# Token shift of a feed-forward's input: matmuls with a shift matrix, or copies by the DMA queue

## The diff under test

The two shift matmuls go. SyncE issues two copies from SBUF to SBUF into a new tile, `x1_late`: its first row is the last row of `x1_prev`, the other 127 rows are the first 127 rows of `x1`. VectorE reads `x1_late` in place of the PSUM bank. The shift matrix and its load go too.

```diff
+            def shift_x1(u, b):                                   # SyncE
+                k = 2 * u + b
+                sp.wait_ge(s["normed"], nth("normed", k - 2))
+                sp.wait_ge(s["x1_kept"], nth("x1_kept", k - 2))
+                sp.sem_inc(sp_gate, 1)
+                sp.dma_start(x1_late[b][0:1, :], x1_prev[b][P - 1:P, :]).then_inc(x1_late_in[b], 16)
+                sp.wait_ge(s["x1_added"], nth("x1_added", k))
+                sp.sem_inc(sp_gate, 1)
+                sp.dma_start(x1_late[b][1:P, :], x1[b][0:P - 1, P:D]).then_inc(x1_late_in[b], 16)
...
                 if mid[1] == 0 and real(mid):
                     load_band(mid[0])
+                C(shift_x1)
                 A(load_x)
...
                 if g == 0:                                         # TensorE, probs_T
-                    pe.wait_ge(s["normed"], nth("normed", k - 1))
                     pe.wait_ge(s["turn_T_kept"], nth("turn_T_kept", k, 0))
...
-            def shift_x1(u, b, after_turns):                      # TensorE
...
-                mm(p_bank[0][:, 0:P], shift[:, 0, :], x1[b][:, P:D], True, False)
-                mm(p_bank[0][:, 0:P], shift[:, 1, :], x1_prev[b][:, :], False, True).then_inc(s["shifted"], 1)
...
                 A(project, 1)
-                C(shift_x1, real(mid))
                 B(scores, 0)
...
             def shifted_stats(u, b):                               # VectorE
                 k = 2 * u + b
-                dve.wait_ge(s["shifted"], nth("shifted", k))
-                nc.vector.bn_stats(stats[:, 1, :], p_bank[0][:, 0:P]).then_inc(s["stats_ready"], 1)
+                dve.wait_ge(x1_late_in[b], 32 * (u + 1))
+                nc.vector.bn_stats(stats[:, 1, :], x1_late[b][:, :]).then_inc(s["stats_ready"], 1)
...
-                nc.vector.tensor_scalar(yn[:, P:D], p_bank[0][:, 0:P], mv[:, 0:1], rstd[:, :], ALU.subtract, ALU.mult)\
+                nc.vector.tensor_scalar(yn[:, P:D], x1_late[b][:, :], mv[:, 0:1], rstd[:, :], ALU.subtract, ALU.mult)\
                     .then_inc(s["normed"], 1)
...
             def keep_x1(u, b):                                     # GpSimd
                 k = 2 * u + b
-                pool.wait_ge(s["shifted"], nth("shifted", k))
+                pool.wait_ge(s["x1_added"], nth("x1_added", k))
+                pool.wait_ge(x1_late_in[b], 32 * u + 16)
```

More of the change, by code:

```diff
@@ L56, in tower_consts @@
     ident = np.eye(P, dtype=f32)
[L57 to L60, removed]
+    return ident, trig, band
 def mla_consts(T):
@@ L791, in mla_stage, with local_tower @@
             mla_output(nc, ident, o_all, emb, wo, h1_dram, tower_in)
-def local_tower(nc, ident_dram, trig_dram, band_dram, shift_dram, h_dram, scale_dram, wqkv_dram, wo_dram,
+def local_tower(nc, ident_dram, trig_dram, band_dram, h_dram, scale_dram, wqkv_dram, wo_dram,
                 lng_dram, lnb_dram, w1_dram, b1_dram, w2_dram, b2_dram):
@@ L836, in local_tower @@
         ident = sb("ident", [P, P])
-        shift = sb("shift", [P, 2, P])
         wqkv = sb("wqkv", [P, 2 * KC * QKV])
@@ L863, in local_tower @@
         x1_prev = [sb(f"x1_prev{b}", [P, P]) for b in range(NB)]
+        x1_late = [sb(f"x1_late{b}", [P, P]) for b in range(NB)]
         out_tile = [sb(f"out_tile{b}", [P, D]) for b in range(NB)]
@@ L896, in local_tower @@
         h_stored = [sem(f"h_stored{b}") for b in range(NB)]
+        x1_late_in = [sem(f"x1_late_in{b}") for b in range(NB)]
         v_back_in = [sem(f"v_back_in{b}") for b in range(NB)]
@@ L904, in local_tower @@
             probs_T_full=4, probs_kept=4, weighed=4, rec_ready=4, o_kept=4, oT_full=2, oT_kept=2,
-            projected=1, x1_added=1, shifted=1, stats_ready=2, mv_ready=1, ve_ready=1, rstd_ready=1, normed=1,
+            projected=1, x1_added=1, stats_ready=2, mv_ready=1, ve_ready=1, rstd_ready=1, normed=1,
             yT_full=1, yT_begun=1, yT_kept=1, expanded=4, hidden_kept=4, gelu_ready=2, ff_ready=2, ffT_full=2, fT_kept=2,
@@ L955, in _ @@
             sp.dma_start(ident[:, :], ident_dram).then_inc(const_in, 16)
-            sp.dma_start(shift[:, :, :], shift_dram.rearrange("a p q -> p a q")).then_inc(const_in, 16)
             sp.dma_start(scales[:, :, :, :].rearrange("p l a d -> p (l a d)"),
@@ L1099, in _ @@
                 sp.wait_ge(x_in[b], 16 * ITERS)
+                sp.wait_ge(x1_late_in[b], 32 * ITERS)
                 sp.wait_ge(h_stored[b], 16 * (ITERS + 1))
@@ L1223, in out_project @@
                 last.then_inc(s["projected"], 1)
-            def shift_x1(u, b, after_turns):
[L1226 to L1232, removed]
-                mm(p_bank[0][:, 0:P], shift[:, 0, :], x1[b][:, P:D], True, False)
-                mm(p_bank[0][:, 0:P], shift[:, 1, :], x1_prev[b][:, :], False, True).then_inc(s["shifted"], 1)
             def norm_T(u, b, after_turns):
@@ L1319, in slot @@
                 C(contract, real(front))
-            pe.wait_ge(const_in, 48)
+            pe.wait_ge(const_in, 32)
             pe.wait_ge(consts_set, 1)
@@ L1657, in slot @@
                     rotary(ahead[0])
-            pool.wait_ge(const_in, 48)
+            pool.wait_ge(const_in, 32)
             pool.wait_ge(consts_set, 1)
@@ L2622, in program @@
               a["mla_w_kvdec"], a["mla_w_q"], a["mla_w_o"], h1, h_versions[0, :, 1:T + 1, :])
-    local_tower(nc, a["ident"], a["trig"], a["band"], a["shift"], h_versions, a["qk_scale"], a["ffn_wqkv"],
+    local_tower(nc, a["ident"], a["trig"], a["band"], h_versions, a["qk_scale"], a["ffn_wqkv"],
                 a["ffn_wo"], a["ffn_ln_g"], a["ffn_ln_b"], a["ffn_w1"], a["ffn_b1"], a["ffn_w2"], a["ffn_b2"])
@@ L2642 @@
     D = L0_tok_embedding.shape[1]
-    ident, trig, band, shift = tower_consts(T // P)
+    ident, trig, band = tower_consts(T // P)
     rope, causal = mla_consts(T)
@@ L2646 @@
     a = dict(
-        ident=ident, trig=trig, band=band, shift=shift, rope=rope, causal=causal, spans=spans, after=after,
+        ident=ident, trig=trig, band=band, rope=rope, causal=causal, spans=spans, after=after,
         pairs=pairs,
```

## What the kernel has to compute

```python
def shift_tokens(t):
    a, s = jnp.split(t, 2, -1)
    s = jnp.pad(s, ((0, 0), (1, 0), (0, 0)))[:, :-1]
    return jnp.concatenate([a, s], -1)
...
def ffn_layer(x, g, bln, W1, b1, W2, b2):
    mu = x.mean(-1, keepdims=True)
    var = ((x - mu) ** 2).mean(-1, keepdims=True)
    xn = (x - mu) / jnp.sqrt(var + 1e-05) * g + bln
    hg = xn @ W1 + b1
    a, gate = jnp.split(hg, 2, -1)
    return a * jax.nn.gelu(gate, approximate=False) @ W2 + b2
for i in range(DEPTH):
    x = attn_layer(shift_tokens(x), Wqkv[i], q_scale[i], k_scale[i], Wo[i]) + x
    x = ffn_layer(shift_tokens(x), ln_g[i], ln_b[i], W1[i], b1[i], W2[i], b2[i]) + x
```

## Where the time went without the edit

| what | value |
|---|---|
| median of three runs | 5325.87 us (5323.97 to 5328.95) |
| the profiled execution, and its span | 5322.98 us, 5321.2 us |
| TensorE busy, of the span | 4811.7 us, 90% |
| VectorE busy | 3388.5 us, 64% |
| TensorE busy in 2000 to 2500 us (tower), granted clock | 481.28 of 500 us, 1.00 |
| the same in 1030 to 1100 us, behind a wait of 34.8 us | 62.16 of 70 us, 0.92 |
| VectorE's waits for the shift matmuls (L1515) | 295.0 us, 96 times, longest 3.2 |
| TensorE's waits for `lt_ff` (L1275), for `lt_out_tile` (L1108) | 64.6 us, 96 times; 46.0 us, 93 times |
| issue to landing, median: `lt_xs` 64 KB, `lt_x` 128 KB, `lt_v_back` 260 KB | 1.8, 2.0, 3.4 us |
| issue to landing of `lt_wqkv`, 3072 KB (min, median, max of 6) | 12.4, 14.5, 17.5 us |

### One profiled run, no edit

The page is one execution under the profiler, slowest core; times in us unless marked ns, Lnnn a source line. Parts: engine busy times, 40 slices in busy tenths (PEclk is TensorE's granted clock), DMA queues, the critical chain, the costliest instruction groups (busy, mean ns, idle before and its releaser), DMA issues. The chain is left out here.

```text
span 5321.2 us, 100707 instructions
## 1 busy us (share of the span) xinstructions
PE 4811.7 (90%) x32560; PEld 3343.7 (63%) x32560; DVE 3388.5 (64%) x6482; ACT 2626.6 (49%) x5782; POOL 1831.7 (34%) x1348
## 2 busy tenths in 40 slices
PE   4699999599999999999999999999999968885999
PEld 2477777466666666666666666666666646664566
DVE  4566666477777777777777777777777756665222
ACT  1233333266666666666666666666666623333222
POOL 1000000154554555544444455445544413332000
PEclk8899999799999999999999999999999989887999
DMA  0000000311112111211121112111211020000000
GB/s 16 0 17 12 12 12 12 126 31 31 31 39 76 31 30 30 82 28 29 31 84 31 31 31 84 31 31 30 60 30 29 26 96 12 12 12 21 5 6 6
DMA packets 139150, 178.60 MB, mean 34 GB/s; under 512 B 27047, under 2 KB 116762, under 8 KB 137180
## 3 DMA queue, kind: packets, MB, share of 16 engines
q1 hardware_dynamic: 138332, 177.47, 11.4%
q0 software_dynamic: 768, 0.53, 0.0%
HBM read 99.01 MB, written 20.99 MB: 23 GB/s over the span
## 5 line engine op out<-in xcount | busy, mean ns | idle before, releaser
L1108 PE MATMUL lt_a<-lt_wqkv,lt_xsT 128*128 (+1 forms) x2304 | 1115.2, 607 | 47.3 <-DVE lt_out_tile L1557 46.0
L1627 POOL TENSOR_TENSOR lt_turn_s<-lt_raw,lt_rot_s 128x512 f32<-128x512 f32 x384 | 525.3, 1389 | 776.3 <-DVE lt_ss L1461 776.3
L1632 POOL TENSOR_TENSOR lt_rn<-lt_ss,lt_minus_half 128x16 f32<-128x16 f32 x192 | 654.9, 3411 | 0.0
L1108 PEld LDWEIGHTS lt_a<-lt_wqkv,lt_xsT 128*128 128x128 f32 x2304 | 393.1, 190 | 372.1 <-issue 361.7
L1108 PE MATMUL lt_o<-lt_w,lt_yT 128*128 128x341 f32 x1536 | 474.3, 451 | 1.2 <-ACT lt_yT L1389 1.2
L1339 ACT ACTIVATE lt_raw<-lt_a 128x512 f32<-128x512 f32 x384 | 228.1, 594 | 490.4 <-PE lt_a L1108 490.4
L1369 ACT ACTIVATE lt_sm<-lt_sm,lt_minus_max 128x128 f32<-128x128 f32 x1536 | 468.5, 391 | 0.6
L621 ACT ACTIVATE ma_probs<-ma_s,ma_bias 128x128 f32<-128x128 f32 (+7 forms) x256 | 189.6, 741 | 413.5 <-DVE ma_bias L568 413.5
L1108 PEld LDWEIGHTS lt_o<-lt_w,lt_yT 128*128 128x128 f32 x1536 | 284.7, 190 | 160.3 <-issue 46.1
L508 PE MATMUL ma_s<-kT_all,ma_qz 128*128 (+3 forms) x768 | 325.8, 536 | 37.7 <-ACT ma_probs L621 28.7
L1647 POOL TENSOR_TENSOR lt_rstd<-lt_ve,lt_minus_half 128x1 f32<-128x1 f32 x96 | 52.6, 548 | 876.8 <-DVE lt_ve L1520 876.8
(11 more groups left out here) (259 smaller groups left out, 10182.8 us busy)
## 6 DMA issues: line engine op xcount, KB each, us to landing
lt_v_back<-lt_v SPq DMA_DIRECT2D x192, 260.0 KB, 3.4
lt_wqkv<-in_ffn_wqkv SPq DMA_DIRECT2D x6, 3072.0 KB, 14.5
lt_xs<-tower_rows SPq DMA_DIRECT2D x192, 64.0 KB, 1.8
lt_x<-tower_rows SPq DMA_DIRECT2D x96, 128.0 KB, 2.0
tower_rows<-lt_out_tile SPq DMA_DIRECT2D x96, 128.0 KB, 1.7
ma_qz<-qT_all SPq DMA_DIRECT2D x64, 128.0 KB, 2.2
lt_w<-in_ffn_w SPq DMA_DIRECT2D x6, 1364.0 KB
lt_trig<-in_trig SPq DMA_DIRECT2D x48, 128.0 KB, 2.1
```

The costliest lines, as they stand in the source:

```text
L1108: return nc.tensor.matmul(out, lhsT, rhs, start=start, stop=stop)
L1627: last = nc.gpsimd.tensor_tensor(turn_s[:, half, :, first:first + H2], raw[b][:, half, :, other:other + H2], rot_s[:, half, first:first + ...
L1632: nc.gpsimd.tensor_tensor(rn[:, half, :], ss[:, half, :], minus_half[:, :], ALU.pow)\
```

## A guess before measuring

The prediction took TensorE to bound the kernel in the tower: 5326 us, less 46 for the matmuls, plus 70 at changes of layer and 10 for the clock, gives 5360 us, 8 times in 10 between 5315 and 5390.

## Measured

New time over old: 1.0564, so slower.

The changed kernel takes 5626.15 us (5622.11 to 5633.65) against 5326.15 us: a ratio of 1.0564, with a 95% interval of 1.0551 to 1.0578. The profiled execution took 5624.06 us, its span is 5622.3 us. The tower's slots can be measured one by one, from the start of VectorE's residual sum in one slot to its start in the next; there are 95 such distances.

What follows compares the result with a forecast made beforehand.

Steps and rivals of the forecast that it cites:

- The step that failed: Ordinary slots: the copy lands in about 2 us, ahead of VectorE's read at 1999.22, so VectorE's waiting for it costs nothing.
- the clock: Idle TensorE may come back at a lower clock for a while, some 10 us in all.
- The step on the changes of layer: Copy queued behind store wait and weight loads: about 15 us at each of four changes, 10 at the fifth, 70 us.
- The term of the gain: Ordinary slots: taking the shift matmuls off TensorE gives back about 0.5 us each, in 91 slots some 46 us.

## Review

### Why the prediction was wrong

The prediction had the right direction (slower) and a time 266 us too low: 5360 us with a range up to 5390, where 5626 was measured. One of its steps failed; the other two held in their mechanism. A slot here is one turn of the engines' loops over a unit of 128 tokens; five of the 95 measured slots stand behind a change of layer, where the queue also loads weights, and 88 are called ordinary.

The step that failed: "The copy is ready in time there", in ordinary slots, since "a load of similar size lands in about 2 us", so that VectorE's waiting for it costs nothing. The comparison went by bytes, and 64 KB are indeed moved in 2 us when the transfer has 128 rows. This one has 127, and all of it went through one DMA engine, at 20 to 24 GB/s: the trace has one short packet at its end (under 512 B, it raises the semaphore), where the 128-row load beside it had 16. VectorE waited 5.3 us for it, the mask of the scores waited behind it, and TensorE stood still for about 2 us (1.9 to 2.6) in every ordinary slot. This is the main cause of the slowdown. With the same 127 rows copied in two pieces of 112 and 15 the kernel took 5357.8 us in place of 5626, and an ordinary slot 33.47 us in place of 36.37. With 128 rows copied in place, unshifted, the kernel took 5349.8 us. The late copy thus costs 2.90 x 88 = 255 us in ordinary slots, by far the largest term: the slots behind the changes of layer add 79, the last two 7, and the matmuls' gain takes 0.44 x 88 = 39 back.

The Trainium skill, DMA: Bandwidth & Descriptors, in its section "Why a DMA increments its semaphore by 16 and not by 1", says that a transfer is shared among the largest number of engines, up to 16, that divides the size of the outermost dimension longer than 1 on both sides, and has 127 partitions go to one engine. The traces agree: 1, 16 and 16 + 15 short packets for 127, 128 and 112 + 15 rows.

These 255 us have two parts. The 36 ordinary slots in which the granted clock stayed at 1.00 took mostly 35.15 or 35.85 us, against 33.07 and 33.83 with the copy in two pieces: about 2.05 us of waiting a slot, 180 us over all 88. The other 75 us, 0.85 a slot on average, are a lower clock. The other 52 slots read 0.95 and took mostly 36.8 or 37.0 us. In one of them TensorE waited 1.93 us, the granted clock right behind that read 0.79 and 0.78 for two stretches of 4 us, between its levels of 2.4 and 1.2 GHz, and the slot took 37.03 us; the next, behind a wait of 2.02 us, kept 1.00 and took 35.19. With the copy in two pieces all 88 read 1.00, so the lower clock came with the late copy. The sizes of the two parts are read from slots; no run separated them. The prediction had allowed for the clock only at changes of layer.

The step on the changes of layer held: the copy stands "behind the wait for the last store and behind the loads of weights", "about 15 us at each of four" and "about 10 us at the fifth", with some 10 us for the clock, 80 in all. The five slots grew by 13.8 to 17.8 us, 79 in all. At the first of them the copy, ready to go when the residual sum ended, was issued 11.5 us later, behind the wait for the last store, and landed behind the weights. With the weights of later layers cut to small pieces the five slots fell from 49.4 to 39.5 us and the kernel from 5626 to 5578 us. A rest of 3.1 us a slot above an ordinary one stayed; by the trace it belongs to the order in which the queue's program waits and issues, which no run changed. That 79 comes so near 80 is partly luck: some 10 of it go with the 127 rows, which the prediction did not have in view, since with the copy in two pieces the five slots grew by 70. The fifth, which has no qkv load, grew by 13.8 us, and by 10.8 with the copy in two pieces.

The term of the gain held too: 46 us were predicted for the two matmuls, and with the matmuls taken away and no copy in their place the kernel took 5284.05 us, 43 less than before (ratio 0.9921, 0.9904 to 0.9937). The summed busy time of the matmul rows, 74 us, would have overstated it, since matmuls overlap in the trace; the distance between the neighbours' starts gave it.

Even with the copy in two pieces the change loses (1.0059, 1.0042 to 1.0075): the 70 us behind the changes of layer exceed what the matmuls gave back. The predicted sum, 5360 us, is near the 5357.8 us of that kernel, in which the copy is in time in ordinary slots as the prediction had it. What moving the copies ahead of the store and the weights would bring was not tried.

### What to carry to other kernels

Price a transfer by the DMA engines that will carry it, not by its bytes alone: look at the row counts of both sides, and cut one that is not shared (127 into 112 and 15); in these traces the count of short packets told how many engines took part. Work that moves from an engine to the one DMA queue also inherits that queue's order, so follow it through the rare slots in which weights and stores stand ahead. And what a late operand costs a busy TensorE can be more than the wait itself, because the clock may fall behind it: here about 0.85 us a slot on top of some 2.

### What the runs showed of the hardware

- A copy of 63.5 KB in 127 rows of 512 B kept VectorE waiting 5.3 us, one of 64 KB in 128 rows 1.7 us; the load of 128 KB issued behind the former landed after 5.0 us, behind the latter after 2.0.
- One transfer of 127 rows left one short packet, one of 128 rows 16, one of 112 and one of 15 rows 16 and 15.
- Idle times of TensorE of about 2 us went with a lower clock in 52 of 88 ordinary slots (0.95 over the slot) and not in the other 36: right behind one of 1.93 us it read 0.79, behind one of 2.02 us the slot kept 1.00. With the copy in two pieces these idle times were gone, and all 88 slots read 1.00.
